# A softmax whose order of work is written out letter by letter, and a new order where two batches meet

## The chip, the cores and the metric

The kernel runs on one core of a Trainium2 chip. The metric is the time of the device for one execution in microseconds (us), the median of several runs. Engines are named as the profile names them: PE (TensorE, matmul), PEld (its weight loads), DVE (VectorE), ACT (ScalarE), POOL (GpSimd) and SP (SyncE, which only issues transfers here).

## The reference, cut to what matters

Two batches of 1024 positions with 512 channels go through four residual blocks, each on a layer norm of its input: a sigmoid attention with 4 heads, a routed feed-forward block, a softmax attention with 32 heads that share one key and one value of width 16, and the same feed-forward block again.

```
x = x + attn_a(layernorm(x))      # sigmoid attention, causal, 4 heads
x = x + ffn(layernorm(x))
x = x + attn_b(layernorm(x))      # softmax attention
x = x + ffn(layernorm(x))

# attn_b, B=2, S=1024, nH=32, d=16
scores = einsum('bqhd,bkd->bhqk', q, k) * d**-0.5 + slope[h] * (pos_k - pos_q)
probs  = softmax(where(pos_k <= pos_q, scores, -1e30), axis=-1)
attn   = einsum('bhqk,bkd->bqhd', probs, v).reshape(B, S, H) @ Wo
```

## The kernel before, in words

`plan()` (L56) writes one list of events for both batches. All engines walk through that same list and each does its part of every event, so the order of the list is the order of the work on every engine; PE, DVE, ACT, POOL and SP each issue strictly in it. An event is either a *unit* (PE fills a place in PSUM, then one engine takes it out) or a *step* (work without such a place).

**Places.** Units use a ring of three pairs of PSUM banks (`NPAIR`, `room` at L886): a unit waits until the unit three back in the ring has been taken out. The small products `mt`, `ot`, `tt`, `wo` (`SINGLES`) use one bank of their own in turn, and each waits until the one before it there has been taken out. The last bank, `aux[0]`, sums the output of the softmax.

**The softmax of a batch**, for query tiles qt = 0..7 of 128 positions, has these pieces, with the letters that the new kernel uses for them:

- M (`max`, PE L1049 with masks L1056 and L1060, DVE L1335): scores with queries on the partitions, of one or more heads; DVE takes their negated maxima over the keys. There are 152 in a batch.
- T (`mt`, PE L1072, DVE L1347 and L1349, SP L673): the maxima of a query tile are transposed, split in two parts and moved by four transfers into rows of `qs`, so that the second product subtracts them. For qt = 1 and qt = 4 SP then issues the transfers of a later stack of queries (`move_stack`, L622 and L630, 28 transfers), ahead of all that stands later on SP.
- E (`exp`, PE L1082, with masks L1087 and L1091 on the diagonal, ACT L881): scores with keys on the partitions, ACT takes their exponentials into one of six buffers `pb`. There are 144 in a batch; those of qt wait for the four transfers of T(qt).
- V (`pv`, PE L931): exponentials times values for two E, summed in `aux[0]`; after the last one of a half of the heads ACT copies the sum out (L796). There are 72 in a batch (a "visit").
- S: `ot` (PE L1098, DVE L1354 and L1359: transposed back and divided by the sums) twice for a query tile, `tt` (PE L1103, ACT L869) and `wo` (PE L1108, DVE L1364: output projection, added to x) once.

**Order before.** `softmax_events()` (L269) computes it. Each group of two E and one V is emitted in the order E M V E M (`GROUP_ORDER`), where M are maxima of a later query tile, spread backwards at up to three in a group (`MAX_RATE`), and the V is that of two groups before (`LAG`). Three maxima in a group give E M V E M M; where no maximum is left, E V E. Maxima that would fall before the first group come ahead of all exponentials (`first`). `put_off` moves T, `ot`, `tt` and `wo` behind the next, second or third V. Written out in letters, one batch begins MMMMTMMMMMMMMTMMMMMMMEMEMMEMEMMEMVEMM, and most of its middle reads VEMMEMVEMMEMVEMM.

**The tail.** The second feed-forward block of the first half of the positions (norm, turn, gate, logits, soft, rT, ins, out) is mixed into the softmax of the last query tiles, one piece after each V from the 53rd on (`TAIL_AT`). In batch 0 the first norm and the turns of batch 1 follow it there.

**Where the batches meet.** After the softmax of batch 0, `sig` units of batch 1 (PE L978: sigmoid scores; ACT L821 to L825; masks on POOL L748) and its `weigh` steps (PE L917; DVE L1256 adds the result to x) stand between the pieces of the second feed-forward block of the second half of batch 0. For batch 1, `norm(b, 1, 0)` and its turns come before `norm(b, 0, 1)`: the first is the norm for the feed-forward block, whose four additions of the bias POOL does at L728 right after the factor of the norm (L722), the second the norm of the attention for positions 512 and up. SP stores two finished tiles at L662 and then loads the same two tiles of x for the next batch at L665.

Of the kernel before, what the change touches and what calls it, by code (L numbers as in the profile page):

```python
# [28 lines left out]
E = 8  # L29
# [15 lines left out]
LEAD = 4  # L45
MAX_RATE = 3
THIRD_BEHIND = 1
MOVE_BEHIND = 4
TAIL_AT = 52
KEYS_AT = 3  # L50
GROUP_ORDER = ("exp", "max", "pv", "exp", "max")
LAG = 2
# [3 lines left out]
def plan():  # L56
# [78 lines left out]
    for b in range(B):  # L135
        if b == 0:
            attn_a(b, 2, 3)
            step("va", b, 1)
            attn_a(b, 3, HA)
        else:  # L140
            step("weigh", b, 2)
            step("weigh", b, 3)
            norm(b, 1, 0)
            turn(b, 1, 0)
            norm(b, 0, 1)
# [8 lines left out]
        if b == 0:  # L154
            norm(b, 1, 0)
        else:
            step("va", b, 1)
        attn_a(b, HA + 1, HA + 2)
        if b == 0:
            turn(b, 1, 0)  # L160
# [34 lines left out]
        first, rest = softmax_events()  # L195

# [15 lines left out]
        for e in first:  # L212
            softmax(e)

# [7 lines left out]
        if b + 1 < B:  # L222
            tail += [lambda: None, lambda: norm(b + 1, 0, 0), lambda: None,
                     lambda: turn(b + 1, 0, 0), lambda: step("qT", b + 1, 0)]
        group = 0
        for e in rest:
            softmax(e)
            if e[0] == "pv":
                group += 1
                if group > TAIL_AT and tail:  # L230
                    tail.pop(0)()
            if e == ("unit", "ot", NT - 1, 1) and b + 1 < B:
                assert not tail
                step("va", b + 1, 0)
                attn_a(b + 1, 0, 1)
# [3 lines left out]
        if b + 1 < B:  # L239
            attn_a(b + 1, 1, 2)  # L240
        turn(b, 3, 1)
        unit("act", "gate", b, 1, 1)
        if b + 1 < B:
            sigs(b + 1, 2)
        unit("dve", "logits", b, 1, 1)
        step("soft", b, 1, 1)
        if b + 1 < B:
            step("weigh", b + 1, 1)
        unit("act", "rT", b, 1, 1)
        unit("dve", "ins", b, 1, 1, 0)  # L250
        unit("dve", "ins", b, 1, 1, 1)
        if b + 1 < B:
            unit("act", "sig", b + 1, 3, 0)
        outs(b, 1, *range(TPC, NT))
        if b + 1 < B:
            unit("act", "sig", b + 1, 3, 2)
# [12 lines left out]
def softmax_events():  # L269

    groups = [(qt, half, kt) for qt in range(NT) for half in range(2) for kt in range(qt + 1)]
    extra = [[] for _ in groups]
    at, room_left = len(groups), 0
    first = []
    for qt in reversed(range(NT)):
        start = qt * (qt + 1) - LEAD  # L280
        if at > start:
            at, room_left = start, MAX_RATE
        us = [("mt", qt)] + [("max", qt, c, g) for c in reversed(range(qt // TPC + 1))
                             for g in reversed(range(0, G, packed(qt, c)))]
        for u in us:
            if room_left == 0:
                at, room_left = at - 1, MAX_RATE
            (extra[at] if at >= 0 else first).insert(0, ("unit",) + u)
            if u[0] == "max":
                room_left -= 1  # L290
    ev = []
    waiting = []
    for n, (qt, half, kt) in enumerate(groups):
        ahead = extra[n]
        waiting.append((qt, half, kt))
        exps = [("unit", "exp", qt, half, kt, gp) for gp in range(2)]
        for what in GROUP_ORDER:
            if what == "exp":
                ev.append(exps.pop(0))
            elif what == "max" and ahead:  # L300
                ev.append(turned_later(ahead.pop(0)))
            elif what == "pv" and len(waiting) > LAG:
# [11 lines left out]
def turned_later(u):  # L314

    return ("late", 1, u) if u[1] == "mt" else u
# [1094 lines left out]
```

## Time and profile before

| | before |
|---|---|
| median of 3 runs | 1020.7 us (1019.08 to 1022.06) |
| the profiled execution's own time | 1028.76 us |
| its span, first to last instruction | 1027.0 us |
| PE busy | 881.4 us (86%) |
| DVE busy | 602.4 us (59%) |
| ACT busy | 457.2 us (45%) |
| POOL busy | 116.5 us (11%) |
| granted clock of PE, mean | 0.953 |

The profiled execution lies 8 us (0.8%) above the median, so what is worked out in its time is scaled by 1020.7/1028.76 = 0.992. Busy shares are means over unlike stages: batch 0 spends 0 to 177 us in the first attention, the first feed-forward block and the queries and keys, and 177 to 493 us in the softmax with the tail; batch 1 does the same from 493 to 679 us and from 679 to 985 us, and what is left is the end of its tail. A granted clock of 1.00 is the higher level of PE's clock (2.4 GHz), and a mean below it says that part of the stretch ran at the lower level (1.2 GHz).

### The profile page before, as it was taken

How to read it: one execution, taken by the hardware profiler on the slowest of the kernel's cores; microseconds unless marked ns; L12 is line 12 of the kernel's file. 1: busy time of each engine (PE TensorE's matmuls, PEld its weight loads, DVE VectorE, ACT ScalarE, POOL GpSimd, SP SyncE). 2: the span in 40 equal slices, each digit the busy share in tenths (PEclk: the TensorE clock that was granted, in tenths of full speed). 3: DMA queues.
4: the chain of work that ended last, by engine and by line, in shares of the span. 5: the costliest groups of instructions: out<-in, count | busy, mean ns of one | idle time of the engine just before them, and what ended most of it. 6: DMA issues, size and time to landing. Idle time of an engine off the chain costs nothing.

```text
span 1027.0 us, 13786 instructions
## 1 busy us (share of the span) xinstructions
PE 881.4 (86%) x5535; PEld 466.6 (45%) x5535; DVE 602.4 (59%) x886; ACT 457.2 (45%) x556; POOL 116.5 (11%) x166
## 2 busy tenths in 40 slices
PE   4989988788988889898877999879899889889966
PEld 3767654433433333344555675444333433333434
DVE  5533563867778778434461354567777786883214
ACT  2443231145555564766423423204455456557712
POOL 5322201000000000201323102110000000001020
PEclk9999999799999999998988999987999999999966
DMA  9000046230050000011020000635002200000101
GB/s 253 2 1 1 1 69 96 36 52 2 3 83 2 1 3 1 3 41 42 1 82 1 1 1 10 106 51 82 5 2 42 43 3 2 1 3 1 41 1 41
DMA packets 36729, 31.00 MB, mean 30 GB/s; under 512 B 9765, under 2 KB 31281, under 8 KB 36602
## 3 DMA queue, kind: packets, MB, share of 16 engines
q1 hardware_dynamic: 36624, 30.10, 14.9%
q8 instruction: 44, 0.72, 0.3%
q14 instruction: 19, 0.16, 0.0%
q10 hardware_dynamic: 42, 0.02, 0.0%
HBM read 8.61 MB, written 4.19 MB: 12 GB/s over the span
## 4 chain that ended last, share of the span: by engine, by line
PE 63%; DVE 12%; ACT 11%; issue 9%; POOL 3%; DMA 1%; ACTq 0%; SPq 0%; DVEq 0%; POOLq 0%
PE aux L931 12%; PE pair L1082 9%; ACT pb L881 8%; PE aux L1108 6%; PE pair L978 6%; PE aux L917 5%; PE pair L1016 5%; PE pair L1049 5%; DVE nmx L1335 3%; PE pair L969 3%; PE pair L1024 3%; DVE st L1239 2%; PE aux L1098 2%; DVE mx L1335 1%; POOL x L728 1%
## 5 line engine op out<-in xcount | busy, mean ns | idle before, releaser
L881 ACT ACTIVATE pb<-pair 128x1024 f32<-128x1024 f32 x288 | 287.4, 1026 | 234.6 <-PE pair L1082 138.5
L1335 DVE TENSOR_REDUCE mx<-pair 128x2 f32<-128x1024 f32 (+3 forms) x216 | 244.2, 1181 | 35.5 <-PE pair L1049 24.3
L1082 PE MATMUL pair<-qs,kst_all 64*128 64x512 f32 x576 | 135.4, 488 | 38.6 <-ACT pb L881 38.5
L931 PE MATMUL aux<-pb,vb 128*32 128x512 f32 x1152 | 153.9, 606 | 1.4 <-ACT xnT L796 1.4
L1049 PE MATMUL pair<-kst_all,qs 64*128 64x512 f32 (+3 forms) x768 | 144.2, 421 | 9.2 <-DVE nmx L1335 4.7
L1082 PEld LDWEIGHTS pair<-qs,kst_all 64*128 64x128 f32 x576 | 52.3, 186 | 135.9 <-ACT pb L881 78.6
L1335 DVE TENSOR_REDUCE nmx<-pair 128x2 f32<-128x768 f32 (+3 forms) x88 | 93.9, 1122 | 11.4 <-PE pair L1060 10.9
L722 POOL TENSOR_TENSOR rstd<-ve,neghalf 128x4 f32<-128x4 f32 x16 | 16.4, 1028 | 690.3 <-DVE ve L1189 690.3
L1049 PEld LDWEIGHTS pair<-kst_all,qs 64*128 64x128 f32 x768 | 71.9, 197 | 40.8 <-DVE mx L1335 19.5
L978 PE MATMUL pair<-work,xnT 128*128 128x512 f32 (+1 forms) x192 | 74.3, 530 | 4.5 <-DVE work L1248 4.2
L1016 PE MATMUL pair<-wT,h_split 128*128 128x512 f32 x256 | 69.3, 414 | 1.1 <-ACT h_split L844 1.1
L917 PE MATMUL aux<-work 128*128 128x128 f32 x576 | 66.8, 276 | 1.1 <-POOL work L748 1.1
L917 PEld LDWEIGHTS aux<-work 128*128 128x128 f32 x576 | 65.5, 192 | 1.8 <-ACT work L825 1.3
L969 PE MATMUL pair<-ident,xn 128*128 128x128 f32 x256 | 42.5, 337 | 25.3 <-DVE xn L1202 25.3
L1108 PE MATMUL aux<-wo,xnT 128*128 128x512 f32 x128 | 62.0, 629 | 1.8 <-ACT xnT L869 1.8
L807 ACT ACTIVATE xnT<-pair 128x1024 f32<-128x1024 f32 x28 | 27.8, 1022 | 79.0 <-PE pair L969 79.0
L1024 PE MATMUL pair<-xnT,wqkv 128*128 128x512 f32 x128 | 57.4, 599 | 4.9 <-ACT xnT L807 4.9
L1016 PEld LDWEIGHTS pair<-wT,h_split 128*128 128x128 f32 x256 | 47.0, 194 | 17.9 <-issue 7.8
L978 PEld LDWEIGHTS pair<-work,xnT 128*128 128x128 f32 x192 | 37.2, 205 | 36.0 <-issue 24.5
L969 PEld LDWEIGHTS pair<-ident,xn 128*128 128x128 f32 x256 | 38.4, 177 | 31.6 <-issue 31.1
L1364 DVE TENSOR_TENSOR x<-aux,x 128x512 f32<-128x512 f32 x16 | 11.1, 692 | 65.6 <-PE aux L1108 65.6
L1056 PE MATMUL pair<-after_q,place 64*128 64x128 bf16 (+2 forms) x352 | 48.8, 270 | 0.0
(149 smaller groups left out, 894.4 us busy)
## 6 DMA issues: line engine op xcount, KB each, us to landing
qs<-qT_hi SPq DMA_DIRECT2D x128, 64.0 KB, 2.4
x<-in_L_attn_a_x_dram SPq DMA_DIRECT2D x8, 512.0 KB, 4.7
qs<-narrow SPq DMA_DIRECT2D x32, 128.0 KB, 4.4
qs<-q_early SPq DMA_DIRECT2D x32, 64.0 KB, 2.4
qs<-h_split SPq DMA_DIRECT2D x32, 64.0 KB, 2.4
out_dram<-xn SPq DMA_DIRECT2D x4, 512.0 KB, 3.0
out_dram<-work SPq DMA_DIRECT2D x4, 512.0 KB, 2.9
signs<-in_L_ffn_weight_dram SPq DMA_DIRECT2D x1, 1024.0 KB, 7.6
```

The lines of the kernel that those rows point to most:

```text
L881: eng.activation(pb[:, n % NPB, :, :], bank[:, :, :], ACT.Exp).then_inc(act_took, 1)
L917: mm = eng.matmul(aux[n % 2][:, lo:lo + P], aw[m % 2][:, i, lo:lo + P], va[:, i, h * P:(h + 1) * P], start=(i == 0), stop=(i == t))
L931: mm = eng.matmul(aux[0][j * QR:(j + 1) * QR, :], vb[:, kt, :], pb[:, exp_index[u["k"]] % NPB, i, :], start=(kt == 0), stop=(kt == qt), ti ...
L969: mm = eng.transpose(bank[:, kt // 2, at:at + P], xn[:, t, kt * P:(kt + 1) * P], ident[:, :])
L978: mm = eng.matmul(bank[:, i - i0, w:CH], xnT[:, h, i * P:(i + 1) * P], qT[:, h, c * CH + w:(c + 1) * CH], start=True, stop=True)
L1016: mm = eng.matmul(bank[:, 0, :], h[:, kt, t % TPC * P:(t % TPC + 1) * P], wT[:, kt, :], start=(h is h_hi and kt == 0), stop=(h is h_lo and ...
L1024: mm = eng.matmul(bank[:, 0, :], wqkv[:, kt, k * P:(k + 1) * P], xnT[:, kt, c * CH:(c + 1) * CH], start=(kt == 0), stop=(kt == KT - 1))
L1049: mm = eng.matmul(bank[:, i, a * w:(a + 1) * w], qs[mine, qt // 2 % NQS, g + a, qt % 2 * P:(qt % 2 + 1) * P], kst[qt // 2][mine, c * CH:c ...
L1056: eng.matmul(last[i][:, :, w - P:w], lower[mine, :], after_q[mine, :].unsqueeze(1).to_broadcast([HP, n, P]), start=False, stop=False, skip ...
L1082: mm = eng.matmul(bank[:, i, :], kst[qt // 2][mine, kt * P:(kt + 1) * P], qs[mine, qt // 2 % NQS, g:g + GQ, qt % 2 * P:(qt % 2 + 1) * P], ...
L1108: mm = eng.matmul(bank[:, 0, :], attT[:, kt * P:(kt + 1) * P], wo[:, kt, :], start=(kt == 0), stop=(kt == KT - 1))
L1335: eng.tensor_reduce(o, bank[:, :, 0:n * w].rearrange("p j (a w) -> p j a w", a=n), AX.X, ALU.max, negate=True).then_inc(dve_took, 1)
```

## The change

1. The order of the softmax is a constant of eight strings, one letter a piece, X being a piece of the tail; `softmax_events()` only deals the pieces out. Maxima, exponentials, visits and singles are the same in number, kind and operands. What changes is which follows which.
2. In each batch the tail's pieces stand at the X.
3. Where the batches meet, the turns of batch 1 come after the last visit, with the two last singles between them, and its `sig` and `weigh` stand at other places between the pieces of the tail.
4. In batch 1, `norm(b, 0, 1)` with its `stats`, and `va`, come before the last `weigh` of the first half, ahead of `norm(b, 1, 0)`, which moves behind `sig` of head 5, as batch 0 has it.
5. SP loads the next batch's x before it stores the finished tiles.

```diff
+SOFTMAX_ORDER = (
+    "MMMMTMMMMEMMEMMMVMEETMMSMMV",
+    "EMSEMMSMEMMMEMMMEVETMEMMEMVMEMVMEMV",
+    "MEMVMMMSEMESMEMVEMEVTEMEVMEMSEEMVMEMV",
+    "EMSEMVMMMSEMEVMEMVMEMMEMSEMEVMEEVTEMESMEMVEMVMEMV",
+    "EMESMEMVEMVMMMSEMMVEMMMVMEMMEMSEMEVMEMVEMESEMEVTEMESMEMVMEMVEMV",
+    "MMMSEMEVEMEVMEMVMEMSEMMVMEMMEMEMESMMEVMEMSMEMVEMEVETMEVEMEVMEMVMEMVEMV",
+    "EEXESEEMVXMEVEMXSEMMVEMVEMVEMESEMEVEMEVMEMVEMXMEMVEMSMXMMSEMXEVMEMVXMEMVEEETXXVV",
+    "SEEXEXXEEVSEEEVVEEXXEEVEEVXVEEESVVEEESEEVEEVEEVVEEESVEEEVVVSSS",
+)
...
         else:
+            for t in range(TPC, NT):
+                step("stats", b, 0, t)
             step("weigh", b, 2)
+            norm(b, 0, 1, 0)
+            step("va", b, 1)
             step("weigh", b, 3)
-            norm(b, 1, 0)
-            turn(b, 1, 0)
-            norm(b, 0, 1)
         turn(b, 0, 1)
         step("qT", b, 1)
...
         attn_a(b, HA, HA + 1)
 
-        if b == 0:
-            norm(b, 1, 0)
-        else:
-            step("va", b, 1)
+        norm(b, 1, 0)
         attn_a(b, HA + 1, HA + 2)
-        if b == 0:
-            turn(b, 1, 0)
+        turn(b, 1, 0)
         unit("act", "gate", b, 0, 0)
...
         if b + 1 < B:
-            tail += [lambda: None, lambda: norm(b + 1, 0, 0), lambda: None,
-                     lambda: turn(b + 1, 0, 0), lambda: step("qT", b + 1, 0)]
-        group = 0
-        for e in rest:
+            tail.append(lambda: norm(b + 1, 0, 0))
+        for e in softmax_events():
+            if e[0] == "behind":
+                if tail:
+                    tail.pop(0)()
+                continue
             softmax(e)
-            if e[0] == "pv":
-                group += 1
-                if group > TAIL_AT and tail:
-                    tail.pop(0)()
-            if e == ("unit", "ot", NT - 1, 1) and b + 1 < B:
+            if b + 1 < B and e == ("unit", "ot", NT - 1, 1):
                 assert not tail
+                unit("act", "turn", b + 1, 0, 0)
+            if b + 1 < B and e == ("unit", "tt", NT - 1):
+                unit("act", "turn", b + 1, 0, 2)
+                step("qT", b + 1, 0)
                 step("va", b + 1, 0)
-                attn_a(b + 1, 0, 1)
 
         assert not tail
         norm(b, 3, 1, TPC - 2)
         if b + 1 < B:
-            attn_a(b + 1, 1, 2)
+            sigs(b + 1, 0)
         turn(b, 3, 1)
+        if b + 1 < B:
+            unit("act", "sig", b + 1, 1, 0)
         unit("act", "gate", b, 1, 1)
         if b + 1 < B:
-            sigs(b + 1, 2)
+            step("weigh", b + 1, 0)
         unit("dve", "logits", b, 1, 1)
         step("soft", b, 1, 1)
         if b + 1 < B:
-            step("weigh", b + 1, 1)
+            unit("act", "sig", b + 1, 1, 2)
+            unit("act", "sig", b + 1, 2, 0)
         unit("act", "rT", b, 1, 1)
+        if b + 1 < B:
+            unit("act", "sig", b + 1, 2, 2)
         unit("dve", "ins", b, 1, 1, 0)
         unit("dve", "ins", b, 1, 1, 1)
-        if b + 1 < B:
-            unit("act", "sig", b + 1, 3, 0)
         outs(b, 1, *range(TPC, NT))
         if b + 1 < B:
-            unit("act", "sig", b + 1, 3, 2)
+            step("weigh", b + 1, 1)
+            sigs(b + 1, 3)
...
 def softmax_events():
+    steps = [(qt, half, kt) for qt in range(NT) for half in range(2) for kt in range(qt + 1)]
+    nexts = {
+        "E": [("unit", "exp") + g + (gp,) for g in steps for gp in range(2)],
+        "M": [("unit", "max", qt, c, g) for qt in range(NT) for c in range(qt // TPC + 1)
+              for g in range(0, G, packed(qt, c))],
+        "T": [("unit", "mt", qt) for qt in range(NT)],
+        "V": [("pv",) + g for g in steps],
+        "S": [("unit",) + u for qt in range(NT) for u in (("ot", qt, 0), ("ot", qt, 1), ("tt", qt), ("wo", qt))],
+    }
+    ev = [("behind",) if what == "X" else nexts[what].pop(0) for what in "".join(SOFTMAX_ORDER)]
+    assert not any(nexts.values())
+    return ev
...
                     eng.wait_ge(xf_added, tile_index(b, 1, t + 1) + 1)
+                    if b + 1 < B:
+                        eng.dma_start(x[:, t:t + 2, :], xv[b + 1, :, t:t + 2, :]).then_inc(x_loaded[t // 2], 16)
                     eng.dma_start(ov[b, :, t:t + 2, :], osb[1][t // TPC][:, t % TPC:t % TPC + 2, :]
                                   ).then_inc(stored[t // 2], 16)
-                    if b + 1 < B:
-                        eng.dma_start(x[:, t:t + 2, :], xv[b + 1, :, t:t + 2, :]).then_inc(x_loaded[t // 2], 16)
```

## Rows read from the trace of the kernel before

**Rows 1.** Stretches of the span: us, busy time (instructions) by engine, PEclk, DMA share, GB/s.

```profile
177.00:222.00 45.00, 35.04 (x321) 19.80 (x317) 37.83 (x44) 14.32 (x16) 4.10 (x2) 0.85 0.33 51
222.00:423.00 201.00, 177.02 (x1293) 73.28 (x1293) 153.55 (x174) 108.20 (x115) 1.40 (x2) 1.00 0.08 12
423.00:473.00 50.00, 47.25 (x295) 20.03 (x292) 16.11 (x30) 37.36 (x46) 4.62 (x4) 1.00 0.14 43
...
528.00:568.00 40.00, 27.23 (x123) 19.27 (x125) 13.29 (x32) 11.04 (x16) 13.85 (x18) 0.79 0.03 12
...
724.00:925.00 201.00, 176.90 (x1293) 73.25 (x1293) 153.57 (x174) 108.18 (x115) 1.37 (x2) 1.00 0.08 12
...
250.00:300.00 50.00, 44.62 (x311) 18.33 (x303) 40.27 (x44) 27.64 (x31) 0.00 (x0) 1.00 0.22 35
```

**Rows 2.** Waits from 222 to 423 us: us in total, times, longest us.

```profile
PE pair L1082 <- ACT pb L881: 16.8, 37, 0.7
```

**Rows 3.** Timeline of PE in a group E M M E M (start, us, ...).

```profile
389.01 0.50 PE L1082 MATMUL pair<-qs,kst_all 64*128 64x512 f32 x2
389.35 0.64 PE L1049 MATMUL pair<-kst_all,qs 64*128 64x512 f32 x4
390.64 0.50 PE L1082 MATMUL pair<-qs,kst_all 64*128 64x512 f32 x2 [0.65 <-ACT pb L881]
...
391.51 1.06 PE L931 MATMUL aux<-pb,vb 128*32 128x512 f32 x8
```

**Rows 4.** Timeline of PE in one of the few groups E M E M.

```profile
371.40 0.40 PE L1082 MATMUL pair<-qs,kst_all 64*128 64x512 f32 x2
372.34 0.50 PE L1049 MATMUL pair<-kst_all,qs 64*128 64x512 f32 x2 [0.54 <-ACT pb L881]
```

**Rows 5.** Timeline of PE, two exponentials' products in a row without a wait.

```profile
281.27 0.73 PE L1082 MATMUL pair<-qs,kst_all 64*128 64x512 f32 x4
```

**Rows 6.** Timeline of DVE, three maxima in a row.

```profile
259.39 3.49 DVE L1335 TENSOR_REDUCE mx<-pair 128x2 f32<-128x1024 f32 x3
```

**Rows 7.** Timeline of PE at the start of the softmax of batch 0.

```profile
192.13 0.27 PE L1072 MATMUL aux<-ident,nmx 128*32 128x128 f32 x1 [2.80 <-DVE nmx L1335]
...
197.56 0.80 PE L1082 MATMUL pair<-qs,kst_all 64*128 64x512 f32 x2
...
198.46 0.88 PE L1049 MATMUL pair<-kst_all,qs 64*128 64x384 f32 x2
...
222.02 0.50 PE L1082 MATMUL pair<-qs,kst_all 64*128 64x512 f32 x2 [0.37 <-ACT pb L881]
```

**Rows 8.** Timeline of SP's issues there.

```profile
196.42 3.65 SPq L622 DMA_DIRECT2D qs<-narrow  x4
...
217.90 0.59 SPq L673 DMA_DIRECT2D qs<-mT_hi  x1
```

**Rows 9.** Timeline of DVE there.

```profile
199.57 0.96 DVE L1335 TENSOR_REDUCE nmx<-pair 128x2 f32<-128x768 f32 x1 [0.33 <-PE pair L1060]
```

**Rows 10.** Timeline of PE where the batches meet.

```profile
476.65 3.65 PE L969 MATMUL pair<-ident,xn 128*128 128x128 f32 x16 [3.58 <-DVE xn L1202]
...
485.35 2.32 PE L978 MATMUL pair<-work,xnT 128*128 128x512 f32 x8
...
497.11 1.98 PE L969 MATMUL pair<-ident,xn 128*128 128x128 f32 x16
```

**Rows 11.** Timeline of DVE there.

```profile
492.82 0.69 DVE L1364 TENSOR_TENSOR x<-aux,x 128x512 f32<-128x512 f32 x1 [6.56 <-PE aux L1108]
...
496.42 1.92 DVE L1202 TENSOR_SCALAR xn<-x,mv,rstd 128x512 f32<-128x512 f32 x4 [1.23 <-POOL rstd L722]
```

**Rows 12.** The chain that ended last, in order of time (start, us, what).

```profile
494.94 2.23 PE aux L917 x20
...
528.28 0.70 DVE x L1256
...
535.16 4.94 POOL x L728 x4
...
541.80 3.66 PE pair L969 x16
```

**Rows 13.** DMA issues: operation, count, KB each, median us from issue to landing.

```profile
x<-in_L_attn_a_x_dram SPq DMA_DIRECT2D x8, 512.0 KB, 4.7
```

More of the change, by code:

```diff
@@ L44 @@
 NKST = sum(2 * P * (a + 1) for a in range(NT // 2))
-LEAD = 4
-MAX_RATE = 3
+SOFTMAX_ORDER = (
[8 more added lines that the diff above has]
+)
 THIRD_BEHIND = 1
 MOVE_BEHIND = 4
-TAIL_AT = 52
 KEYS_AT = 3
-GROUP_ORDER = ("exp", "max", "pv", "exp", "max")
-LAG = 2
 SINGLES = ("mt", "ot", "tt", "wo")
@@ L193, in plan @@
         unit("act", "v", b, 0)
-        first, rest = softmax_events()
         def softmax(e):
@@ L211, in plan @@
         unit("act", "v", b, 1)
-        for e in first:
-            softmax(e)
         tail = [lambda: norm(b, 3, 0), lambda: turn(b, 3, 0), lambda: unit("act", "gate", b, 1, 0),
@@ L269, in softmax_events @@
 def softmax_events():
[L275 to L302, printed above, removed]
-                q2, h2, k2 = waiting.pop(0)
-                ev.append(("pv", q2, h2, k2))
-                ev += after(q2, h2, k2)
-        ev += [turned_later(u) for u in ahead]
@@ L307, in softmax_events @@
-    for q2, h2, k2 in waiting:
-        ev.append(("pv", q2, h2, k2))
-        ev += after(q2, h2, k2)
-    return first, put_off(ev)
-def turned_later(u):
-    return ("late", 1, u) if u[1] == "mt" else u
-def after(qt, half, kt):
-    if kt < qt:
-        return []
-    return [("late", 1, ("unit", "ot", qt, half))] + ([("late", 2, ("unit", "tt", qt)), ("late", 3, ("unit", "wo", qt))] if half == 1 else [])
-def put_off(ev):
-    out, late = [], []
-    for e in ev:
-        if e[0] == "late":
-            late.append([e[1], e[2]])
-            continue
-        out.append(e)
-        if e[0] == "pv":
-            for x in late:
-                x[0] -= 1
-            out += [x[1] for x in late if x[0] <= 0]
-            late = [x for x in late if x[0] > 0]
-    return out + [x[1] for x in late]
+    steps = [(qt, half, kt) for qt in range(NT) for half in range(2) for kt in range(qt + 1)]
```

## The prediction

> **What bounds the kernel now.** I read the stretches of the span first [rows 1]. In the middle of the softmax, from the first exponentials of query tile 2 (222 us) to those of tile 7 (423 us), PE is busy 177.0 of 201 us at the full clock, DVE 153.6 and ACT 108.2. Batch 1 repeats it to 0.1 us (724 to 925), so what one batch gains counts twice. PE sets the pace there with 24.0 us idle; the end of the softmax (423 to 473) adds 2.75 us, and its start (177 to 222) 10, where DVE is busy 37.8 of 45.
>
> The waits say what the idle time is [rows 2]: 37 times in the middle, 16.8 us in all, an E waited for ACT to release its bank pair, 0.45 us each. The timeline shows how [rows 3]: E at 389.01, two M right behind it, and the next E, which needs the pair of the first, begins 0.65 us late at 390.64. PE is quicker through two products than ACT through one eviction. Counting the old order from the code, 74 products of a middle return to a pair with nothing but two other E or M between, 38 of them an E after an E: the 37 waits. The M that return bare (33) wait little, since the E beside them has already waited.
>
> **The softmax's new order, middle and end.** The same count on the eight strings gives 18 bare returns instead of 74, 3 of them E after E. Elsewhere a V (1.06 us [rows 3]), a single or a tail piece lies between and covers the eviction. Runs of MMM stand before an S that is `wo`, so DVE works them off beneath it. I price the 18 at the 0.45 us of an E that waited: 8.1 us. For a norm in the tail I keep 2 us of the idle (a choice). The end keeps its 2.75, and the first E of tile 7 comes sooner after its T than before: between T(1) at 192.13 [rows 7] and the next issue behind its four transfers at 196.42 [rows 8] lie 4.3 us, for which the new order has some 3 us of PE work, so 1 us more. Idle thus goes from 26.75 to 13.9: **12.9 us gained**. Bounds: 0, if other waits take each place, and 21, if all bare returns are covered too.
>
> A product that waited is also slower itself: alone it shows 0.50 us [rows 3], while two in a row take 0.73 together [rows 5], 0.14 less apiece. With 19 waits fewer (37 to 18) that is **2.7 us**; bounds 0 and 5.2. Busy time alone would not show this term, for it counts as busy. The Trainium skill (Perfetto Trace Analysis, Identifying the Most-Contended Engine) says that matmul busy share is no good measure of the distance from the limit. Rows 3 and 5 agree; by busy time alone the sum would lose 5.4 us over both batches.
>
> Two V and a few tail pieces move from the end stretch into the middle; over both that is nothing. The singles are now covered by products between them; I count nothing for them, their waits lying in the idle already priced.
>
> **The start.** This part I expect to lose. E now stand between the first M, but E of tile 2 cannot start before its maxima land, and SP issues those behind the 28 transfers that follow T(1): first stack issue 196.42, next maxima 217.90 [rows 8], E at 222.02 after a short wait [rows 7]. From T(1) to that E lie 29.9 us, nearly all SP. So T(1) sets it, and the new strings put 14 M, 4 E and a V before T(1) instead of 12 M. Two M are 1.9 us of DVE [rows 9]: the lower bound. If the 4 E also delay DVE, at the low clock 0.9 us each from one start to the next [rows 7], and the V twice its 1.06, it is 7.6. I take **4.5 us lost**, halfway, as DVE has M queued over part of it. The work before that E is otherwise the same (33 M against 35, 12 E, 4 V).
>
> One batch: −12.9 − 2.7 + 4.5 = −11.1; both **−22.2 us**.
>
> **Where the batches meet.** Before, the turns of batch 1 wait 3.58 us for their norm, with the visits of the softmax queued behind them on PE, and then take 3.65 us at the low clock, where the same work takes 1.98 [rows 10]. Now the norm comes some visits before the turns: −3.6 − 1.7. In return the turns of batch 0's second half stand closer behind the last `wo`: from its addition to its first normed tile 4.2 us pass [rows 11], and PE has two score units, 2.3 us [rows 10], to cover it: +2. Together −3.3; bounds +2 (the norm as late as before) and −5.3.
>
> The second place is 528 to 568, 12.8 us idle at a clock of 0.79 [rows 1]. Its chain [rows 12]: the attention's addition at 528.28, a norm for the feed-forward block, POOL's four bias additions (4.94 us), and only behind them on POOL the other norm's factor, so that the turns start at 541.80, 13.5 us later. The change puts that other norm first. What is then late is x: its load can be issued only after the last `out`. From that product's end about 2 us pass on ACT and DVE, 4.7 for the load [rows 13], some 3.6 for statistics and norm as in rows 11: 10.3. PE has three `weigh` of 2.2 [rows 12] and two score units, 9.0. So 1.3 us idle, and 2 for the turns' way back through ACT and DVE, in place of 12.8: −9.5, and the turns at full clock again −1.7 twice: −12.9. Bounds 0 and −16. `va` on POOL moves ahead with the norm, and the bias additions moved behind have until the feed-forward's `out`; both free. The load issued before the store brings x about 0.4 us earlier and is in this sum; the store behind it delays nobody but the norm, which waits for x longer.
>
> Together −16.2. **Sum:** −38.4 us on the profiled execution's 1028.8: 990.4. That execution lies 0.8% above the median; scaled by 0.992 it gives **983 us**.
>
> **Rivals.**
> (a) *DVE becomes the bound.* No long stretch shows DVE busier than 40.3 of 50 us [rows 1]; my middle, 189 us, asks 85% of it. Against: three M in a row run at 1.16 us each without a gap [rows 6], and E M E M V needs 2.3 of DVE for 2.6 of PE. For: strict order with three pairs. At 80.5%, with 7 us more DVE work moved in from the start and the end (an estimate: two M and four tail passes of about an M's size), the middle takes 200, the end 46, the start +4.5: nothing gained in a batch, only the 16 where they meet: 1004. [...]
> (b) *Slower: alternation trades one wait for two.* In E M E M an M takes an E's pair, and in the rare place that has it before, M waited 0.54 us for ACT [rows 4]. If a third of the middle's 219 E and M wait so, V between or not, idle is 39 us instead of 24: with the start +20 a batch, less 16: 1045. It decides from a mean wait of about 0.10 us over a batch's 296 E and M; now it is 0.09. Against it: those waits come where no V lies between, and the strings have 3 such places.
> (c) *Better: every return is covered.* Idle of 3 us in the middle, start +1.9, both places at their best: about 955.
>
> **How the numbers follow.** Forecast 0.60, (a) 0.25, (b) 0.08, (c) 0.07. The sum's own bounds give 960 to 1003. To leave out no more than 2 in 10 the range reaches from 957, into (c), to 1007, past (a). A difference of 0.3% (3 us) is about what a measurement of this kernel can tell. (a) spreads by some 15 us, so 0.03 of it falls within 0.3%; faster 0.89, same 0.03, slower 0.08.
>
> **What would show it.** Right: the waits of E for ACT in the middle fall from 37 to under 15, a middle (first E of tile 2 to first of tile 7) of 185 to 193 us with DVE busy 85%; that first E 26 to 30 us or more after T(1), and 2 to 8 us later after the softmax's first M; no stall over 2 us in the turns between the batches, and POOL's bias additions behind the turns of the second half. Wrong: M waiting for DVE all over the middle (a), or E and M for ACT in turn (b); a start that reaches tile 2 no later than before.

## The result, and the profile after

| | before | after |
|---|---|---|
| median of the runs (4 each, on one chip) | 1020.2 us (1019.08 to 1022.06) | 950.7 us (944.52 to 956.04) |
| ratio, 95% interval | | 0.930 (0.927 to 0.934) |
| profiled execution, span | 1027.0 us | 942.8 us |
| PE busy | 881.4 us (86%) | 841.4 us (89%) |
| DVE busy | 602.4 us (59%) | 602.1 us (64%) |
| granted clock of PE, mean | 0.953 | 0.973 |

The change takes 69.4 us off the median; 37.7 were forecast (1020.7 to 983). The direction was right, the size was not: 951 lies below the range of 957 to 1007. The profiled execution of before lay 8 us above its median and that of after lies 6 below its own, so some 14 of the 84 us between the two spans are differences between executions; 6.0 of them lie ahead of the first M of batch 0 (174.7 us before, 168.7 after), where both kernels do the same work. I therefore compare stretches of the softmax of batch 1, where both traces have the same work, and medians for whole kernels.

Stretches of the span of after, with the columns of [rows 1]: us, then the busy time of PE, PEld, DVE, ACT and POOL with their instructions, PEclk, DMA share, GB/s.

```profile
168.70:216.00 47.30, 32.68 (x344) 18.82 (x343) 38.54 (x47) 14.81 (x17) 4.11 (x2) 0.94 0.36 56
216.00:399.00 183.00, 179.11 (x1357) 76.47 (x1357) 159.28 (x185) 112.65 (x123) 6.03 (x5) 0.99 0.08 13
399.00:437.20 38.20, 38.20 (x236) 16.95 (x236) 14.45 (x30) 30.74 (x37) 1.02 (x1) 1.00 0.19 56
478.00:507.00 29.00, 25.08 (x130) 17.82 (x130) 18.53 (x37) 10.95 (x19) 10.68 (x16) 1.00 0.26 73
...
623.10:671.50 48.40, 34.88 (x343) 20.55 (x343) 38.60 (x47) 14.81 (x17) 4.11 (x2) 0.85 0.36 58
671.50:856.60 185.10, 179.92 (x1357) 76.57 (x1357) 159.38 (x185) 112.64 (x123) 6.03 (x5) 0.98 0.08 13
856.60:894.80 38.20, 38.20 (x236) 16.93 (x236) 9.61 (x17) 30.73 (x37) 0.00 (x0) 1.00 0.08 28
```

And the same three stretches of batch 1 in the trace of before, bounded by the same events (first M, first E of tile 2, first E of tile 7, last E):

```profile
676.60:724.00 47.40, 37.77 (x354) 21.47 (x353) 39.96 (x48) 14.64 (x17) 4.10 (x2) 0.82 0.34 55
724.00:925.70 201.70, 177.60 (x1301) 73.63 (x1301) 153.57 (x174) 108.88 (x116) 2.07 (x2) 1.00 0.08 12
925.70:975.00 49.30, 46.55 (x290) 19.68 (x286) 14.87 (x27) 36.66 (x45) 3.95 (x4) 1.00 0.06 22
```

Subtract PE's busy time from each stretch. Middle and end together: before 251.0 us, 224.2 busy and 26.9 idle; after 223.3 us, 218.1 busy and 5.2 idle. The idle time has all but gone, and PE is busy 6.0 us less with the same products. In the middle PE is now at 97 to 98%, and in the end of the softmax at 100%. DVE goes from 76 to 86 or 87% of the middle, and PE waits for it for 1.9 us there (1.1 + 0.8 in the list below). Only the start is no shorter than it was.

The waits of PE in the middle of batch 0, 216 to 399 us (total, times, longest). The line of [rows 2], 16.8 us in 37 waits of an E for ACT, has no successor:

```profile
PE pair L1030 <- DMA qs<-mT_lo: 9.0, 4, 7.4
PE pair L997 <- DVE mx L1283: 1.1, 3, 0.4
PE pair L1030 <- DVE mx L1283: 0.8, 3, 0.3
```

What is left is mostly the first E of a query tile waiting for its maxima: 7.4 us once, for tile 2, and 1.6 us for the other tiles. The 7.4 us end where the middle begins and belong to the start; the other waits, 3.5 us, are nearly all of the middle's 3.9 us of idle time. The timeline of PE shows the new pattern (E is L1030, M L997, V L879, `wo` L1056; compare [rows 3]):

```profile
307.86 0.43 PE L997 MATMUL pair<-kst_all,qs 64*128 64x512 f32 x2
308.22 1.07 PE L879 MATMUL aux<-pb,vb 128*32 128x512 f32 x8
309.21 0.50 PE L1030 MATMUL pair<-qs,kst_all 64*128 64x512 f32 x2
309.55 0.40 PE L997 MATMUL pair<-kst_all,qs 64*128 64x512 f32 x2
309.88 1.07 PE L879 MATMUL aux<-pb,vb 128*32 128x512 f32 x8
310.87 0.96 PE L997 MATMUL pair<-kst_all,qs 64*128 64x512 f32 x6
311.77 3.70 PE L1056 MATMUL aux<-wo,xnT 128*128 128x512 f32 x8
```

No line has a bracket, so none waits: between two uses of a pair lies a V (1.07 us), or the `wo` of 3.70 us behind three M in a row (the 0.96 with x6), under which DVE works these off.

### The profile page after: what moved, and what is told of

Read it like the earlier page. It is cut to its first block, busy times and chain, and to the rows that moved or that the text cites. A ratio compares the mean times of both kernels' runs of the same rounds, so it can differ in the third digit from the quotient of the medians.

```text
span 942.8 us, 13786 instructions
## 1 busy us (share of the span) xinstructions
PE 841.4 (89%) x5535; PEld 450.9 (48%) x5535; DVE 602.1 (64%) x886; ACT 454.1 (48%) x556; POOL 117.3 (12%) x166
## 3 DMA queue, kind: packets, MB, share of 16 engines
q1 hardware_dynamic: 36624, 30.10, 16.2%
## 4 chain that ended last, share of the span: by engine, by line
PE 64%; DVE 13%; issue 8%; SPq 6%; ACT 3%; DMA 2%; POOL 2%; DVEq 0%; POOLq 0%
PE aux L879 13%; PE pair L1030 9%; PE pair L997 7%; PE aux L1056 6%; PE pair L926 5%; PE pair L964 5%; PE aux L865 5%; DVE mx L1283 4%; SPq L578 3%; PE pair L972 3%; SPq L621 2%; PE pair L917 2%; DVE nmx L1283 2%; DVE st L1187 2%; DMA qs<-mT_lo 2%
## 5 line engine op out<-in xcount | busy, mean ns | idle before, releaser
L829 ACT ACTIVATE pb<-pair 128x1024 f32<-128x1024 f32 x288 | 284.2, 1027 | 196.6 <-PE pair L1030 134.1
L879 PE MATMUL aux<-pb,vb 128*32 128x512 f32 x1152 | 153.2, 611 | 0.0
L1030 PE MATMUL pair<-qs,kst_all 64*128 64x512 f32 x576 | 130.2, 470 | 24.9 <-DMA qs<-mT_lo 21.2
L997 PE MATMUL pair<-kst_all,qs 64*128 64x512 f32 (+3 forms) x768 | 142.4, 411 | 7.2 <-DVE nmx L1283 4.5
L1283 DVE TENSOR_REDUCE nmx<-pair 128x2 f32<-128x768 f32 (+3 forms) x88 | 93.6, 1121 | 22.3 <-PE pair L1008 22.1
L997 PEld LDWEIGHTS pair<-kst_all,qs 64*128 64x128 f32 x768 | 70.7, 196 | 71.6 <-DVE nmx L1283 19.3
L1030 PEld LDWEIGHTS pair<-qs,kst_all 64*128 64x128 f32 x576 | 52.9, 187 | 108.2 <-issue 34.2
L926 PE MATMUL pair<-work,xnT 128*128 128x512 f32 (+1 forms) x192 | 67.8, 492 | 4.3 <-DVE work L1196 3.9
L1056 PE MATMUL aux<-wo,xnT 128*128 128x512 f32 x128 | 59.1, 605 | 0.9 <-ACT xnT L817 0.9
L926 PEld LDWEIGHTS pair<-work,xnT 128*128 128x128 f32 x192 | 34.3, 190 | 31.0 <-issue 22.9
L1004 PE MATMUL pair<-after_q,place 64*128 64x128 bf16 (+2 forms) x352 | 47.3, 263 | 0.0
L1187 DVE BATCH_NORM_STATS2 st<-x 128x6 f32<-128x512 f32 x64 | 40.1, 680 | 9.7 <-DMA x<-in_L_attn_a_x_dram 9.5
L879 PEld LDWEIGHTS aux<-pb,vb 128*32 128x32 f32 x1152 | 24.9, 108 | 42.2 <-issue 32.0
L917 PE MATMUL pair<-ident,xn 128*128 128x128 f32 x256 | 34.0, 289 | 12.0 <-DVE xn L1150 12.0
```

Source lines behind the costliest of these rows:

```text
L829: eng.activation(pb[:, n % NPB, :, :], bank[:, :, :], ACT.Exp).then_inc(act_took, 1)
L879: mm = eng.matmul(aux[0][j * QR:(j + 1) * QR, :], vb[:, kt, :], pb[:, exp_index[u["k"]] % NPB, i, :], start=(kt == 0), stop=(kt == qt), ti ...
L917: mm = eng.transpose(bank[:, kt // 2, at:at + P], xn[:, t, kt * P:(kt + 1) * P], ident[:, :])
L926: mm = eng.matmul(bank[:, i - i0, w:CH], xnT[:, h, i * P:(i + 1) * P], qT[:, h, c * CH + w:(c + 1) * CH], start=True, stop=True)
L997: mm = eng.matmul(bank[:, i, a * w:(a + 1) * w], qs[mine, qt // 2 % NQS, g + a, qt % 2 * P:(qt % 2 + 1) * P], kst[qt // 2][mine, c * CH:c ...
L1030: mm = eng.matmul(bank[:, i, :], kst[qt // 2][mine, kt * P:(kt + 1) * P], qs[mine, qt // 2 % NQS, g:g + GQ, qt % 2 * P:(qt % 2 + 1) * P], ...
```

## The experiments

Ratios are to the kernel before, run on the same chip beside each. A difference to the new kernel (950.7 us) is one between medians of different chips, on which the kernel before had 1020.2 to 1022.1 us. The bounds of a stretch are always the same events. Edits of the order are shown as letters; the kernels break the strings at other places.

**1. The order of the letters alone**, with parts 3 to 5 of the change undone, so that the turns of batch 1 stand ahead of the last two visits again.

```diff
         if b + 1 < B:
-            tail.append(lambda: norm(b + 1, 0, 0))
+            tail += [lambda: norm(b + 1, 0, 0), lambda: turn(b + 1, 0, 0), lambda: step("qT", b + 1, 0)]
...
         for e in softmax_events():
...
+            if e[0] == "pv":
+                group += 1
+                if group >= 70 and tail:
+                    tail.pop(0)()
```

> The new order of the softmax with the old order where the batches meet. If the order of the letters made most of the gain (theory A: batch 1's softmax, from its first M to its last wo, took 305.2 us before and 279.2 after), both batches give 26 to 30 us each: 961 to 968 us. If the letters are worth only the 11.1 us a batch of the prediction and the rest of the 69 us came from the places where the batches meet and from the differences between executions (theory B): about 998 us. In the trace under A: first E of tile 2 to first E of tile 7 in 183 to 186 us in both batches, the turns of batch 1 still waiting over 2 us for their norm or for ACT.

Measured: 961.3 us, ratio 0.940 (0.936 to 0.944), 59.8 us less than before. The middles of both batches:

```profile
222.10:405.20 183.10, 179.50 (x1355) 76.57 (x1356) 159.31 (x185) 112.57 (x123) 6.02 (x5) 0.98 0.08 13
687.20:871.40 184.20, 179.12 (x1355) 76.48 (x1356) 159.25 (x185) 112.57 (x123) 6.01 (x5) 0.99 0.08 13
```

They are the middles of the whole change, to 1 us. The letters make some 60 of the 69 us (57 to 65 by the interval). Theory B falls. One thing expected did not come: the turns of batch 1 wait for nothing in this trace, since the letters alone, with their X, already place the norm seven visits earlier than before.

**2. The places where the batches meet alone**, with the old order of the softmax.

```diff
 SOFTMAX_ORDER = (
-    "MMMMTMMMMEMMEMMMVMEETMMSMMV",
+    "MMMMTMMMMMMMMTMMMMMMMEMEMMEMEMMEMVEMMEMVSTEEMVSEMMEMVSEMMEMVSSEMMEMVEMMEMVSEMMEV",
...
 )
```

> The old order of the softmax in letters, with the new order where the batches meet. Theory A: 69 less 52 to 59 leaves 10 to 17 us for it, so 1003 to 1010 us; the prediction's own term was 16.2. Theory B: 45 us or more, so under 980 us. In the trace: 201 us from the first E of tile 2 to that of tile 7 as before, and from the last out of batch 0 to the last weigh of batch 1 about 76 us instead of 85.

Measured: 1011.3 us, ratio 0.988 (0.984 to 0.992), 9.7 us less than before by the medians and 8 to 17 by the interval. 59.8 + 9.7 is the whole's 69.4, so by the medians the two parts hardly act on each other. The middle takes 201.5 us in both batches, as before. By events, from the first E of tile 7 to the last `out` of batch 0 the trace has 93.4 us instead of 97.0, and from there to the last `weigh` of the first attention 77.2 instead of 85.3. Between the two the change shifted work: one `weigh` (2.4 us) and one `sig` (1.7) left the first stretch for the second. Like for like the first place gained nothing (0.6 us lost) and the second gained 12.2. With the new letters the first place even lost: experiment 1 takes 78.9 us there and the whole change 79.1, with those 4.1 us of work less and a granted clock of 1.00 in both, so 4.3 us lost like for like. With the norm early already, the new order of this place only cost.

**3. Visits moved.** Which bare returns wait? Of each E M V E M in a middle the V goes behind the second M (a stretch over the end of the fourth string and the beginning of the fifth):

```diff
-EMESMEMVEMVMEMVEMESMEMVEMVMMMS
+EMESMEMEMVVMEMEMVESMEMEMVVMMMS
```

> The new kernel with 13 visits of each batch's middle moved behind the next E M, so that E M V E M becomes E M E M V: same pieces, 36 bare returns instead of 15. Theory length (a bare return waits for what is left of about 1.6 us from the start of the product that took the pair, and E M E lasts only about 1.0): 26 more waits of about 0.5 us, 13 us a batch, 26 in all: about 977 us. Theory kind (only an E after E M M waits, returns of E M E M were free or nearly so in the new kernel, 0.06 us each): under 4 us in all, about 952 us.

Measured: 970.8 us, ratio 0.949 (0.944 to 0.953): 20 us slower than the new kernel. In all 12 visits of a batch move, not 13. Waits for DVE and timeline of PE in the middle (E is L1028 here, M L995):

```profile
PE pair L1028 <- DVE mx L1281: 6.0, 10, 0.9
PE pair L995 <- DVE mx L1281: 1.1, 3, 0.4
```

```profile
250.56 0.50 PE L995 MATMUL pair<-kst_all,qs 64*128 64x512 f32 x2
250.90 0.40 PE L1028 MATMUL pair<-qs,kst_all 64*128 64x512 f32 x2
251.13 0.40 PE L995 MATMUL pair<-kst_all,qs 64*128 64x512 f32 x2
252.38 0.50 PE L1028 MATMUL pair<-qs,kst_all 64*128 64x512 f32 x2 [0.86 <-DVE mx L1281]
```

The first M ends at 251.06, and the E that needs its pair begins 1.32 us later, at 252.38; in [rows 3] the E ended at 389.51 and its pair came back 1.13 us later. So a pair is away for at least 1.1 us after an E and 1.3 after an M, and a return waits for that less what runs between. It can be more: where DVE has several maxima in a row, returns in the new kernel wait although a V lies between (an M at 286.65 us for 0.38 us, 2.2 us after the last product of its pair; DVE works off four maxima from 284.23 to 288.85). Of the 26 returns of the kinds E after M E M and M after E M E 12 waited, 0.64 us on average: 11 E and one M, since the wait of the E covers that of the M behind it. Theory kind falls; theory length holds, at about half the number of waits it gave, and with 20 us for its 26.

**4. Singles back beside the visits.** In each middle 22 `ot`, `tt` and `wo` stand directly behind a V (the third string):

```diff
-    "MEMVMMMSEMESMEMVEMEVTEMEVMEMSEEMVMEMV",
+    "MEMVMMMEMEMEMVSEMEVSTEMEVMEMEEMVSMEMV",
```

> The new kernel with the ot, tt and wo of each batch's middle put back directly behind a visit, the order of E, M, V and T kept. They then no longer lie between products of the ring of pairs: 74 bare returns in a middle, as many as before the change, but of other kinds. Theory cover (a single lengthens the way between two uses of a pair; about every second bare return of the kinds E M E M waits, 0.6 us, as in the run with visits moved): some 27 more waits, 16 us a batch, 30 us in all: about 980 us. Theory visits (the prediction counted nothing for the singles' places; the V cover what there is): under 5 us, about 953 us.

Measured: 1015.9 us, ratio 0.994 (0.992 to 0.997), 65 us slower than the new kernel: nearly all of the gain is gone. The middles, and the timeline behind three M in a row that no single follows:

```profile
222.90:440.70 217.80, 195.30 (x1355) 80.04 (x1355) 159.78 (x185) 113.56 (x123) 5.99 (x5) 0.93 0.07 11
715.40:928.50 213.10, 191.01 (x1355) 78.58 (x1355) 159.62 (x185) 113.56 (x123) 6.00 (x5) 0.96 0.07 12
```

```profile
786.70 0.97 PE L995 MATMUL pair<-kst_all,qs 64*128 64x512 f32 x6
788.52 0.50 PE L1028 MATMUL pair<-qs,kst_all 64*128 64x512 f32 x2 [0.86 <-DVE mx L1281]
789.65 0.50 PE L995 MATMUL pair<-kst_all,qs 64*128 64x512 f32 x2 [0.63 <-DVE mx L1281]
790.78 0.61 PE L995 MATMUL pair<-kst_all,qs 64*128 64x512 f32 x2 [0.63 <-DVE mx L1281]
```

Where a `wo` followed, three M were free; without it they cost 2.1 us. Idle time in a middle rises from 3.9 and 5.2 us to 22.5 and 22.1, about the 16 us expected. Beside it PE is busy 16 and 11 us longer with the same products, at a granted clock of 0.93 and 0.96 where the new kernel has 0.99 and 0.98; that part I had not expected, and theory cover's 980 us was 36 us too low. The trace separates most of it. 28.8 and 17.6 us of the two middles ran at the lower level of the clock (1.2 GHz), and 4.3 and 6.2 us of the new kernel's. One such piece begins at 234.6 us, right behind an E and an M that waited 0.53 and 0.64 us:

```profile
234.60:241.40 6.80, 6.42 (x39) 2.52 (x38) 4.41 (x4) 2.23 (x3) 0.00 (x0) 0.50 0.00 0
```

A matmul of a V takes 1061 ns at that level and 604 at the higher, so some 10 of the 16 us and 5 of the 11 are the clock (an estimate from these two means). At the higher level M, E and V take as long as in the new kernel, to 5 ns on average; the other 6 us in each middle are not accounted for further, and products that ran alone are a candidate.

**5. Singles apart in the old order.** The counterpart: 14 singles of each middle go ahead of an E that used to wait, in the kernel of experiment 2.

```diff
-VSEMMEMVSEMMEMVSEMMEMV
+VEMMSEMVEMMSEMVEMMSEMV
```

> The old order of the softmax with the new order where the batches meet (1011.3 us), but 14 singles of each middle that stood behind a visit stand in the next E M M E, ahead of its second E: V S E M M E becomes V E M M S E. Theory cover: 14 of the 38 waits of E for ACT go, 14 x 0.45 us of idle and 14 x 0.11 us of products that no longer run alone, 7.8 us a batch, 16 in all: 995 to 996 us. Theory single (a single between other products waits itself for DVE or ACT, or delays the pieces behind it): under 4 us, 1007 to 1012 us.

Measured: 1006.3 us, ratio 0.985 (0.979 to 0.990), against 0.988 (0.984 to 0.992) in experiment 2: not to be told apart, and in time not what theory cover gave. In the trace the middles are 196.1 us instead of 201.5. PE's waits for ACT and for the maxima in the first of them:

```profile
PE pair L1028 <- ACT pb L827: 9.0, 21, 0.7
PE pair L995 <- DVE mx L1281: 3.8, 6, 0.7
```

E waits for ACT 21 times where experiment 2 has 37 (16.8 us), so the covers did what theory cover said. But M now waits 3.8 us for DVE, where experiment 2 has no such line, and the end of the softmax is 1.6 us longer. Covering the E alone in groups of E M M lets the next engine show. Singles between are needed (experiment 4) and not enough; that the spread of the maxima is what else it takes is argued, not shown by a run of its own.

**6. The stack in two parts.** The start is as long as before. PE's and SP's timelines in the new kernel say why:

```profile
203.19 0.28 PE L1020 MATMUL aux<-ident,nmx 128*32 128x128 f32 x1
...
215.99 0.79 PE L1030 MATMUL pair<-qs,kst_all 64*128 64x512 f32 x2 [7.41 <-DMA qs<-mT_lo]
```

```profile
191.48 3.58 SPq L570 DMA_DIRECT2D qs<-narrow  x4
...
211.46 0.60 SPq L578 DMA_DIRECT2D qs<-qT_hi  x1
212.10 0.59 SPq L621 DMA_DIRECT2D qs<-mT_hi  x1
```

T(2) is done at 203.5, but its maxima stand behind the 28 stack transfers that SP issues from 191.48 to 212.06.

```diff
-                if e[1] == "mt" and e[2] == THIRD_BEHIND:
-                    step("stack", b, 2)
+                if e[1] == "mt" and e[2] < 2:
+                    step("stack", b, 2, e[2])
...
-            def move_stack(b, a):
+            def move_stack(b, a, part=None):
+                first, last = {None: (0, 28), 0: (0, 12), 1: (12, 28)}[part]
```

> The new kernel with the 28 transfers of the third stack in two parts: 12 behind T(0) and 16 behind T(1), so that SP is free when T(2) has been split. Theory queue: the 7 us that the first E of tile 2 waits for its maxima in each batch go, 6 to 7.5 us a batch: 936 to 939 us. Theory DVE: the maxima are what holds the start (DVE is busy 38.5 of its 47.3 us), so the wait goes elsewhere and 0 to 3 us a batch are gained: 945 to 951 us.

Measured: 933.1 us, ratio 0.915 (0.909 to 0.922), 17.6 us less than the new kernel. The start of batch 0:

```profile
174.60:214.70 40.10, 32.53 (x344) 18.76 (x343) 37.07 (x46) 14.53 (x17) 4.11 (x2) 0.96 0.39 63
```

It takes 40.1 us instead of 47.3, and 39.9 instead of 48.4 in batch 1. Theory queue holds. DVE is now busy 37.1 of the 40 us, so this start has little left to give in this form.

**7. The stack behind T(2)**, one constant, to see whether the split is needed.

```diff
-THIRD_BEHIND = 1
+THIRD_BEHIND = 2
```

> The new kernel with all 28 transfers of the third stack behind T(2) instead of T(1): one constant. The first E of tile 2 then finds its maxima as early as in the run with the stack in two parts (40 us after the first M). Theory stack: the stack then ends at about 227 us on the scale of that run's batch 0 plus its way, and the first M of tile 4, which reads it, would be due at about 227 too, so it waits 2 to 4 us in each batch: 4 to 8 us slower than the stack in two parts, 937 to 941 us. Theory free (M of tile 4 is late enough): 933 us.

Measured: 946.5 us, ratio 0.927 (0.923 to 0.932), 13 us slower than the split. The first M of tile 4 on PE in batch 0:

```profile
234.19 0.80 PE L997 MATMUL pair<-kst_all,qs 64*128 64x512 f32 x2 [3.41 <-DMA qs<-qT_hi]
```

The start is 39.7 us, but this M waits for the stack, and the middles take 187.4 and 188.7 us instead of 181.9 and 183.0. Theory stack, and beyond its bounds (13 us for 4 to 8): the queue's delay has moved to the next reader, and costs 13 us there of the 17.6 that the split saved.

**8. The old start** before the new middle, to test the term of 4.5 us.

```diff
-    "MMMMTMMMMEMMEMMMVMEETMMSMMV",
-    "EMSEMMSMEMMMEMMMEVETMEMMEMVMEMVMEMV",
+    "MMMMTMMMMMMMMTMMMMMMMEMEMMEMEMMEMVEMMEMVSTEEMVSEMMEMVSEMMEVEMVMEMVMMMSEMESMEMVEM",
...
```

> The new kernel with the old letters up to the first E of tile 2 (all maxima of tiles 0 and 1 ahead of any E), the new letters from there on. The prediction's term: the new start costs 4.5 us a batch, so this is 9 us faster than the new kernel, about 942 us, with 43 us from the first M to the first E of tile 2. Theory now (T(1) comes 2 to 3.5 us earlier after the first M, but what lies between T(1) and that E is longer by as much): 47 us from the first M to that E as in both kernels, and 949 to 953 us.

Measured: 972.6 us, ratio 0.953 (0.948 to 0.957), which neither theory gave. The start takes 47.5 us in both batches, as theory now said and against the prediction's 43. The rest was no clean test: I had put the tail's pieces at the same count of E, and some came one to three letters earlier than in the new strings. In tile 6 `ins` came ahead of T, and an `ot` then waited 2.3 us for DVE's copy of the maxima, an M 1.8. Tile 6 took 62.5 us instead of 51.5.

**9. Part 4 undone**, the old order of the norms in batch 1.

```diff
         else:
-            for t in range(TPC, NT):
-                step("stats", b, 0, t)
             step("weigh", b, 2)
-            norm(b, 0, 1, 0)
-            step("va", b, 1)
             step("weigh", b, 3)
+            norm(b, 1, 0)
+            turn(b, 1, 0)
+            norm(b, 0, 1)
...
```

> The new kernel with part 4 undone: in batch 1 the norm of the feed-forward block and its turns before the norm of the attention's second half again. Theory place (this order made all of the gain of the second place, 12.2 us when the 4.1 us of work that moved there are counted): 9 to 13 us slower, 960 to 964 us, with a stall of over 5 us before the turns of batch 1's second half, and POOL's bias additions ahead of the factor. Theory load (with x loaded first the norm comes late in either order): under 4 us slower.

Measured: 968.2 us, ratio 0.949 (0.944 to 0.954), 17.5 us slower. PE and POOL there:

```profile
508.14 3.64 PE L920 MATMUL pair<-ident,xn 128*128 128x128 f32 x16 [5.55 <-DVE xn L1153]
516.15 3.65 PE L920 MATMUL pair<-ident,xn 128*128 128x128 f32 x16 [4.37 <-DVE xn L1153]
```

```profile
509.51 4.94 POOL L679 TENSOR_TENSOR x<-x,bias_bc 128x512 f32<-128x512 f32 x4 [2.10 <-DVE xn L1153]
514.40 1.02 POOL L673 TENSOR_TENSOR rstd<-ve,neghalf 128x4 f32<-128x4 f32 x1
```

The chain of [rows 12] is back: the second factor on POOL starts when the four additions end. From the last `out` of batch 0 to the last `weigh` it is 87.1 us instead of 75.8, 11.3 more: theory place. The rest arises ahead of the place that this run undoes, from the last `wo` of batch 0 to its last `out` (40.4 us at a granted clock of 0.79, against 33.1 at 1.00 in the new kernel's profiled execution, and 33.1 to 39.3 in the other kernels here with the same order of work in that stretch). I do not count that part as a cost of the norms; no run isolates it.

**10. Part 5 undone**, store before load.

```diff
-                    if b + 1 < B:
-                        eng.dma_start(x[:, t:t + 2, :], xv[b + 1, :, t:t + 2, :]).then_inc(x_loaded[t // 2], 16)
                     eng.dma_start(ov[b, :, t:t + 2, :], osb[1][t // TPC][:, t % TPC:t % TPC + 2, :]
                                   ).then_inc(stored[t // 2], 16)
+                    if b + 1 < B:
+                        eng.dma_start(x[:, t:t + 2, :], xv[b + 1, :, t:t + 2, :]).then_inc(x_loaded[t // 2], 16)
```

> The new kernel with part 5 undone: SP stores the finished tiles first and then loads the next batch's x. The prediction put 0.4 us on it. Theory order (the load lies on the way from the last out of batch 0 to the turns of batch 1, one issue on SP earlier): 0.4 to 1 us slower, 951 us, not to be told from the new kernel. Theory contention (the stores take the transfer engines from the load): 3 us or more slower, and the statistics of batch 1's second half begin that much later.

Measured: 956.8 us, ratio 0.936 (0.932 to 0.940), which overlaps the new kernel's interval (0.927 to 0.934). In the trace the last two statistics of batch 1's second half begin 4.75 us after the last addition of batch 0's `out`, against 4.17 in the new kernel: 0.6 us, as theory order has it.

**11. The split and a later `weigh`.** PE and POOL in the new kernel, where the batches meet:

```profile
452.94 1.98 PE L917 MATMUL pair<-ident,xn 128*128 128x128 f32 x16 [2.16 <-DVE xn L1150]
...
460.34 2.47 PE L865 MATMUL aux<-work 128*128 128x128 f32 x20 [2.92 <-issue]
```

```profile
454.31 4.95 POOL L676 TENSOR_TENSOR x<-x,bias_bc 128x512 f32<-128x512 f32 x4 [2.20 <-DVE xn L1150]
459.21 1.53 POOL L696 TENSOR_SCALAR_AFFINE_SELECT work<-work 128x128 f32<-128x128 f32 x6
```

The `weigh` of head 0 starts right after the first four of these masks, and they stand behind four additions of the bias. The profile names no releaser for the 2.92 us ("issue"); the times say so, and the next edit tests it.

```diff
-        if b + 1 < B:
-            step("weigh", b + 1, 0)
         unit("dve", "logits", b, 1, 1)
         step("soft", b, 1, 1)
         if b + 1 < B:
             unit("act", "sig", b + 1, 1, 2)
+            step("weigh", b + 1, 0)
             unit("act", "sig", b + 1, 2, 0)
```

> The third stack in two parts as in the run before, and weigh of batch 1's head 0 moved behind logits, soft and one sig unit. In the new kernel it waits 2.9 us for a mask that POOL does only after four additions of the bias (4.95 us). Theory POOL: two products of 0.9 us go ahead, the wait shrinks to about 1 us: 1.9 us faster than 933, about 931 us. Rival: the wait only moves, for what comes behind (rT, ins) waits for ACT and DVE then: 933 us.

Measured: 931.7 us, ratio 0.913 (0.909 to 0.916), the lowest median here, 19 us below the new one. The `weigh` no longer waits:

```profile
452.87 1.03 PE L942 MATMUL pair<-fold,xn 128*128 128x8 f32 x8 [0.81 <-ACT xn L783]
453.75 0.90 PE L928 MATMUL pair<-work,xnT 128*128 128x256 f32 x4
454.49 2.40 PE L867 MATMUL aux<-work 128*128 128x128 f32 x20
```

In its place `logits` waits 0.8 us. By the median the difference to the split alone is 1.4 us, within its intervals.

## Why the prediction was right or wrong

**The bound.** Right. PE set the pace in the middle, most of its idle time was the 37 waits of E for ACT (16.8 of 24 us), and with them the time went. What moved it was the letters (experiment 1). The Trainium skill says of such repeating gaps that they can mean too few places in SBUF or PSUM (Perfetto Trace Analysis, Optimization Strategy). The trace agrees that a place was missing at the time; with the same three pairs the order alone brought the idle time of middle and end from 26.9 to 5.2 us.

**Idle time of middle and end: the step that failed.** The prediction left 13.9 us; 5.2 are left. "I price the 18 at the 0.45 us of an E that waited: 8.1 us" was the largest error. The list of events has 15 such returns in the middle and none in the end, not 18, and on the timeline 3 of the 15 wait for over 0.1 us, all 15 together 1.1 us. I had priced a return by its kind. Experiment 3 shows what counts: the pair is away 1.1 or 1.3 us or more after its product, and the products between pay that off. The three E after E M M that the new strings keep begin 1.27 to 1.97 us after the end of the E before, for two M with their masks run between, and none of them waits. The 2 us for a norm in the tail and the 2.75 us of the end are gone as well; the first E of tile 7 does wait, 0.6 us for the 1 forecast. What the 5.2 us hold beside these is 1.1 us of returns that do have a V or a single between, and 2.3 us of first E of other tiles waiting for their maxima; the sum had neither. The case "every return is covered", which I had at 0.07, is near what happened there.

**Products that ran alone: mis-sized.** 2.7 us were forecast from 19 waits fewer; PE's busy time fell by 6.0. On the timeline 64 gaps of over 0.03 us in middle and end became 13, so 51 waits went instead of 19, at 0.12 us each instead of 0.14. I had counted the E alone and left out the short waits of M, T and the singles. The 6.0 are rather too few: 6.2 us of the new middle ran at the lower clock, and in experiment 6, where middle and end of batch 1 are wholly at 1.00, PE is busy 215.5 us, 8.7 less than before.

**Singles.** "I count nothing for them" was true of their own waits only. As covers, as which the count of bare returns had them, they carry the order: beside the visits again, they cost 65 us (experiment 4), part of it through the clock.

**The start: wrong.** 4.5 us lost were forecast in each batch; it was 0 and 1.0. T(1) did come 1.9 and 3.5 us later after the first M, as its bounds allowed. But I had taken the 29.9 us from T(1) to the first E of tile 2 as SP's and fixed, and they shrank to 27.9 and 27.4. Before, that E did not wait for its maxima. In batch 1 the last of its four transfers landed at 721.95, and the E came 2.1 us later, behind other products on PE and a wait for ACT:

```profile
724.05 0.50 PE L1082 MATMUL pair<-qs,kst_all 64*128 64x512 f32 x2 [0.37 <-ACT pb L881]
```

In the new kernel it starts 0.13 us after the landing. This slack took up 2.0 us of the delay in batch 1; in batch 0, where it was 0.4, SP's transfers took 1.8 us less from T(1) to the landing, and why is not shown. In the new kernel the gate is as described: SP's 28 transfers hold that E, in the open now with 7.4 us of wait, and undoing it gave 17.6 us (experiment 6).

**Where the batches meet.** 16.2 us were forecast; 9.7 are measured by the medians and 13.1 in the traces (from the first M of batch 0 to that of batch 1, 501.9 us before and 488.8 in experiment 2). The second place held: 12.2 us like for like for 12.9, by the mechanism named, POOL's factor behind its bias additions (experiment 9). The first place failed: 3.3 forecast, nothing gained, and with the new letters 4.3 lost (experiment 2). The 3.58 us of [rows 10] went, and the 2.16 us that I had put on the turns of batch 0's second half came; what I had not listed was the `weigh` behind POOL's masks, 2.92 us (experiment 11).

**The rivals.** (a) DVE as the bound: it was busy 86 to 87% of the middle, for 85% in the forecast, and PE waited for it 1.9 us there. In the start, once SP is out of the way, it is the nearest to full: 37.1 of 40.1 us; no run shows whether it binds there. (b) An M that waits in turn with the E: where E M E M V stand bare, it is nearly always the E that waits and not the M (experiment 3).

**The sum.** In a batch the softmax gained 26.7 us (21.7 idle, 6.0 busy, less 1.0 of start) for 11.1 forecast: 31 us over both. The places fell 3 to 6 us short. That leaves the forecast 25 to 28 us too high, of the 32 by which it missed the median; the other 4 to 7 have no cause shown and are within what executions of one kernel differ by (12 us between the fastest and the slowest of the new one).

## What to carry to other kernels

Price a return to a buffer by time and not by count: how long the buffer is away after its product, with what its engine has queued ahead, less what runs between the two uses. Small products that use no place of the ring are worth most as covers between its products, behind runs whose eviction takes longest, and not beside other products that already cover. A queue that issues many transfers in order is part of the critical path of whatever small transfer stands behind them; split the long run, and look who reads the late half.

## What the runs showed of the hardware that was not expected

DVE can be 87% busy over 183 us in strict order with three pairs, and PE waits for it 1.9 us in all. Moving 22 singles of a middle beside the visits added not only 17 to 19 us of idle time but 11 to 16 us of busy time, with the granted clock at 0.93 and 0.96 where it had been 0.99 and 0.98; a matmul of `wo` then took 662 ns on average instead of 605 (batch 1), which is 7 of 48 at the lower clock and the rest as before. And SP's issue alone, 28 transfers in 20.6 us, held PE for 7 us in each batch, with the transfer engines 36% busy in the start.
